# Blank rows written only behind each expert's last row, and the first layer's rows fetched during the channel stage

### Which function is being tuned?

```
x  = x + tanh(gate) * channel_attention(layernorm(x), ctx)     # 8 heads of 32 rows, softmax over 512 channels
x  = x + tanh(gate) * ffn(layernorm(x))                                  # 512 -> 1408 -> 512, weights rebuilt from 4-bit codes
x  = x + tanh(gate) * token_attention(layernorm(x), ctx)                 # 16 heads of 32, causal softmax
x  = x + tanh(gate) * moe(layernorm(x))                                  # shared expert + 2 of 8 experts per token
```

### What was edited?

- `REGION`, the rows kept for one expert in `sorted_dram`, goes from 2048 to 2176. The eight transfers of ScalarE go. SyncE writes 1024 blank rows behind the last region (for tiles past the last used one) at the start of attention(0), and, after group 3's `places`, 128 blank rows behind each expert's last row: VectorE copies the eight row numbers to integers, SyncE loads each into a register and issues one transfer of 129 KB at that address. It waits for all nine before the tile loads. The tile table is 8 wide where it was 7.
- `mix_dram` is laid out with the four items of a group next to each other, so a group's mixed rows are 128 pieces of 8 KB in one transfer; the inverse sums likewise. A group then takes 3 transfers instead of 17. `store_mix` writes 2 KB rows 32 KB apart.
- Within the channel stage SyncE now fetches the sums of groups 0, 1 and 2 (at g = 12, 19, 27), stores their inverses (16, 23, 31; VectorE inverts at 15, 22, 30), loads the mixed rows of groups 0 and 1 (17, 24), their inverse sums (19, 26) and group 0's x (21), all behind that g's own transfers. The rows go to parts of `experts`, free in this stage. GpSimd has no loads after its last item.
- In the tokens block SyncE issues: x of group 1, the sums of group 3, three transfers for group 2, then `v_ctx`, `k_t`, then waits for the last inversion (at the start of attention(0)), stores it, and writes the 1024 blank rows. GpSimd divides at c = 1 and 6, VectorE prepares group 1 from k = 2, normalizes it at k = 5 and 6, and prepares group 2 from k = 7.

```diff
-REGION = 2048
+REGION = 2048 + P
...
-    SUMS_AT = 12
+    SUMS_AT = (12, 19, 27)
+    INVERT_AT = (15, 22, 30)
+    BACK_AT = (16, 23, 31)
+    ROWS_AT = {17: 0, 24: 1}
+    INVERSE_AT = {19: 0, 26: 1}
+    X_AT = 21
...
-                sp.dma_start(dram["mix"][g // 2, g % 2], mixed[g % 2][:, :]).then_inc(mix_out[g % 2], 16)
+                sp.dma_start(dram["mix"][g % 2, :, g // 2, :], mixed[g % 2][:, :]).then_inc(mix_out[g % 2], 16)
...
-                if g == SUMS_AT:
-                    tokens.load_sums(sp, 0, sums)
-                if g == SUMS_AT + 5:
-                    tokens.store_inverse(sp, 0, sums)
+                if g in SUMS_AT:
+                    mix_stored(SUMS_AT.index(g) + 1)
+                    tokens.load_sums(sp, SUMS_AT.index(g), sums)
+                if g in BACK_AT:
+                    tokens.store_inverse(sp, BACK_AT.index(g), sums)
+                if g in ROWS_AT:
+                    tokens.load_rows(sp, ROWS_AT[g])
+                if g in INVERSE_AT:
+                    tokens.load_inverse(sp, INVERSE_AT[g])
+                if g == X_AT:
+                    tokens.load_x(sp, 0)
...
-            tokens.load_rows(pool, 0, tokens.first_in)
-            tokens.load_inverse(pool, 0, tokens.first_in)
...
+    def load_rows(self, sp, g):
+        rows = self.dram["mix"].rearrange("q (j r) b d -> (q j) r b d", j=4)[:, 0:16, self.group(g), :]
+        sp.dma_start(self.bufs[g][1].rearrange("p t d -> p (t d)"), rows.rearrange("h r b d -> h r (b d)")).then_inc(self.arrived(g), 16)
...
-            first.load_sums(sp, 1, sums)
-            load_group(1)
-            first.load_sums(sp, 2, sums)
+            first.load_x(sp, 1)
+            first.load_sums(sp, 3, sums)
+            first.load_rows(sp, 2)
+            first.load_inverse(sp, 2)
+            first.load_x(sp, 2)
             load_v(0)
             load_k(0, 0)
             load_k(0, 1)
-            load_group(2)
-            first.load_sums(sp, 3, sums)
+            first.store_inverse(sp, 3, sums)
+            sp.wait_ge(s["const2"], 3)
+            blank_rows(slice(E * REGION, E * REGION + 8 * P), 8)
...
-                    load_group(3)
+                    first.load_rows(sp, 3)
+                    first.load_inverse(sp, 3)
+                    first.load_x(sp, 3)
...
+            sp.wait_ge(s["ends_known"], 1)
+            for e in range(E):
+                end = sp.value_load(row_end[0:1, e:e + 1], min_val=0, max_val=E * REGION - P)
+                blank_rows(bass.ds(end, P), 1)
+            sp.wait_ge(T["blank_out"], 16 * (E + 1))
             sp.wait_ge(s["scattered"], 16 * 2 * TT * GROUPS)
...
-                if c in (4, 7):
-                    first.divide(pool, 1 + (c - 4) // 3)
-                if 5 <= c < 9:
-                    first.norm.rsqrt(pool, 1, c - 5)
+                if c in (1, 6):
+                    first.divide(pool, 1 + c // 6)
+                if 2 <= c < 6:
+                    first.norm.rsqrt(pool, 1, c - 2)
...
+                if g == GROUPS - 1:
+                    dve.tensor_copy(row_end[:, :], filled[0:1, :]).then_inc(s["ends_known"], 1)
...
-                if k in (2, 4):
-                    first.invert(dve, k // 2, sums)
-                n, m = (1, k - 5) if k < 8 else (2, k - 8)
-                if m >= 0:
+                n, m = (1, k - 2) if k < 7 else (2, k - 7)
+                if 0 <= m < 3:
...
-                if k in (8, 9):
-                    for t in ((0, 1), (2, 3))[k - 8]:
+                if k in (5, 6):
+                    for t in ((0, 1), (2, 3))[k - 5]:
                         first.normal(dve, 1, t)
...
-                    if g == 0 and k < 8:
-                        blank_rows(k)
```

More of the change, by code:

```diff
@@ L667, in store_mix, with mix_stored @@
                 sp.wait_ge(mix_used, g + 2)
-                sp.dma_start(dram["mix"][g // 2, g % 2], mixed[g % 2][:, :]).then_inc(mix_out[g % 2], 16)
+                sp.dma_start(dram["mix"][g % 2, :, g // 2, :], mixed[g % 2][:, :]).then_inc(mix_out[g % 2], 16)
+            def mix_stored(n):
+                for par in range(2):
+                    sp.wait_ge(mix_out[par], 64 * n)
             load_vt(0)
@@ L743, in _ @@
                     heads.ln_stats(dve, b, b % 2, b // 2)
-                if g == SUMS_AT + 3:
-                    tokens.invert(dve, 0, sums)
+                if g in INVERT_AT:
+                    tokens.invert(dve, INVERT_AT.index(g), sums)
                 reduces(g, 4, STEP)
@@ L928, in __init__ @@
         self.T, self.dram = T, dram
-        own = [rows[:, TT * i:TT * (i + 1), :] for i in range(3)]
         eighth = lambda i: T["experts"][:, 4096 * i:4096 * (i + 1)]
-        spare = [eighth(i).bitcast(F32).rearrange("p (t d) -> p t d", t=TT) for i in range(4)]
-        self.bufs = [own, [None, spare[0], spare[3]], [None, spare[1], spare[2]], [None, spare[0], spare[3]]]
+        spare = [eighth(i).bitcast(F32).rearrange("p (t d) -> p t d", t=TT) for i in range(6)]
+        self.bufs = [[rows[:, 0:TT, :], spare[0], spare[1]], [None, spare[2], spare[3]], [None, spare[0], spare[1]], [None, spare[2], spare[3]]]
+        self.first_in_place = spare[5]
         self.first_state = [T["experts"][:, 16384 + 2048 * i:16384 + 2048 * (i + 1)].bitcast(FP16).rearrange("p (k n) -> p k n", k=4) for i in range(2)]
@@ L944, in __init__, with group @@
         self.z1_done = sem("tok_z1_done")
+    def group(self, g):
+        return slice(g * self.TT, (g + 1) * self.TT)
     def load_sums(self, sp, g, sums):
         wait(sp, self.inv_out, g * 16)
-        rows = self.dram["mix"][g * self.TT:(g + 1) * self.TT].rearrange("b q (j r) m -> (b q j) r m", j=4)
-        sp.dma_start(sums[:, :], rows[:, 16, :].rearrange("h (c m) -> h c m", c=4)).then_inc(self.sums_in, 16)
+        rows = self.dram["mix"].rearrange("q (j r) b m -> (q j) r b m", j=4)[:, 16, self.group(g), :]
+        sp.dma_start(sums[:, :], rows.rearrange("h b (c m) -> h (b c) m", c=4)).then_inc(self.sums_in, 16)
     def invert(self, dve, g, sums):
@@ L1150, in keep, with blank_rows @@
                     sp.dma_start(dram["kept"][t], X[g][:, t, :]).then_inc(s["res_out"], 16)
-            def load_group(g):
-                first.load_rows(sp, g, first.group_in[g % 2])
-                first.store_inverse(sp, g, sums)
-                first.load_inverse(sp, g, first.group_in[g % 2])
-            first.load_sums(sp, 1, sums)
-            load_group(1)
-            first.load_sums(sp, 2, sums)
+            def blank_rows(at, n):
+                sp.dma_start(dram["sorted"][at].rearrange("(p r) c -> p r c", p=P),
+                             blank.bitcast(BF16).unsqueeze(1).to_broadcast([P, n, ROW])).then_inc(T["blank_out"], 16)
+            first.load_x(sp, 1)
[3 more added lines that the diff above has]
+            first.load_x(sp, 2)
             load_v(0)
```

60 lines of the change are left out of this document (24 added, 36 removed).

### What does the profiler show before the change?

The page is one execution under the profiler, slowest core; times in us unless marked ns, Lnnn a source line. Parts: engine busy times, 40 slices in busy tenths (PEclk is TensorE's granted clock), DMA queues, the critical chain, the costliest instruction groups (busy, mean ns, idle before and its releaser), DMA issues. The chain is left out here.

```text
span 1180.8 us, 20262 instructions
## 1 busy us (share of the span) xinstructions
PE 991.0 (84%) x7310; PEld 449.3 (38%) x7340; DVE 858.0 (73%) x1325; ACT 630.5 (53%) x1069; POOL 532.4 (45%) x744
## 2 busy tenths in 40 slices
PE   6698869999999997886687599899888996697993
PEld 3244512222222221242243245444444454453551
DVE  8989779999999996744575464697688746854553
ACT  6699638889888886931022134442443343252440
POOL 5600426767675653114523233454477534433550
PEclk9899959999999998999798898999899987668996
DMA  5030043545444346149049970711039502003437
GB/s 183 10 99 1 27 143 101 165 130 162 137 138 157 111 141 145 51 108 183 6 99 217 210 158 13 168 38 36 1 83 151 90 5 85 1 14 98 133 114 284
DMA packets 110440, 123.88 MB, mean 105 GB/s; under 512 B 17651, under 2 KB 85382, under 8 KB 110342
## 3 DMA queue, kind: packets, MB, share of 16 engines
q1 hardware_dynamic: 72230, 69.44, 21.5%
q0 software_dynamic: 20576, 35.18, 11.5%
q10 hardware_dynamic: 17536, 17.97, 7.9%
HBM read 75.57 MB, written 54.05 MB: 110 GB/s over the span
## 5 line engine op out<-in xcount | busy, mean ns | idle before, releaser
L737 DVE TENSOR_REDUCE maxima<-score_ps 128x2 f32<-128x1024 f32 x256 | 298.2, 1221 | 35.0 <-PE score_ps L775 34.5
L853 ACT ACTIVATE exp<-score_t_ps 128x512 f32<-128x512 f32 x512 | 278.4, 598 | 55.5 <-PE score_t_ps L793 44.9
L818 PE MATMUL mix_ps<-exp,weights_then_stacks 128*32 128x256 f32 x2048 | 173.6, 412 | 10.9 <-ACT mixed L867 10.9
L1244 POOL TENSOR_TENSOR masked<-masked,max 128x512 f32<-128x512 f32 x64 | 66.7, 1042 | 110.8 <-DVE max L1348 110.7
L1892 ACT ACTIVATE silu<-bank 128x512 f32<-128x512 f32 x44 | 26.2, 597 | 168.7 <-PE bank L1628 124.4
L775 PE MATMUL score_ps<-weights_then_stacks 48*128 48x512 f16 x512 | 102.3, 395 | 14.7 <-DMA weights_then_stacks<-pieces_dram 6.9
L793 PE MATMUL score_t_ps<-weights_then_stacks 49*128 49x512 f16 x512 | 101.7, 393 | 6.6 <-DMA weights_then_stacks<-maxima_rows 3.4
L818 PEld LDWEIGHTS mix_ps<-exp,weights_then_stacks 128*32 128x32 f32 x2048 | 56.9, 149 | 108.7 <-issue 51.7
L399 PE MATMUL nf_acc<-w_step,w_diag 128*128 128x512 bf16 (+1 forms) x264 | 59.3, 377 | 15.4 <-POOL w_diag L270 9.8
L1653 PE MATMUL bank<-w3T,tile_rows 128*128 128x512 bf16 x248 | 69.8, 379 | 0.7 <-issue 0.5
L1679 PE MATMUL bank<-ident,probs 128*128 128x128 f32 x256 | 46.6, 312 | 28.1 <-ACT probs L1913 18.5
(11 more groups left out here) (247 smaller groups left out, 2055.1 us busy)
## 6 DMA issues: line engine op xcount, KB each, us to landing
sorted_dram<-zeros ACTq DMA_DIRECT2D x8, 2193.0 KB, 32.0
weights_then_stacks<-pieces_dram SPq DMA_DIRECT2D x128, 96.0 KB, 2.3
mix_dram<-mixed SPq DMA_DIRECT2D x32, 256.0 KB, 2.4
pieces_dram<-tile_rows POOLq DMA_DIRECT2D x28, 256.0 KB, 2.8
experts<-in_e_w POOLq DMA_DIRECT2D x24, 256.0 KB, 5.4
w1T<-sorted_dram SPq DMA_DIRECT2D x39, 129.0 KB, 2.2
weights_then_stacks<-in_ctx_v SPq DMA_DIRECT2D x16, 256.0 KB, 3.5
v_ctx<-in_ctx SPq DMA_DIRECT2D x4, 1024.0 KB, 5.6
```

The source lines that it names most:

```text
L737: dve.tensor_reduce(both, sps[s % 2][:, :, :], AX, ALU.max).then_inc(s_used, 1)
L818: ins = pe.matmul(mix_ps[32 * j:32 * j + 2 * R, cols], vt[b % 2][:, t, :, 4 * (g % 2) + j], ex[2 * t + j % 2][:, j // 2, cols], start=(r = ...
L853: act.activation(ex[s][:, a, :], stp[u % BANKS][:, :], ACT.Exp, scale=0.25).then_inc(st_used, 1)
L1244: pool.tensor_tensor(m[:, :, :], m[:, :, :], top[u % 2][:, :].unsqueeze(2).to_broadcast([P, 4, P]), ALU.subtract).then_inc(s["shifted"], 1)
```

### What were the times without the change?

| | us |
|---|---|
| median of three runs | 1184.43 |
| the profiled execution, its own time | 1182.64 |
| its span (first to last instruction) | 1180.8 |
| channel stage | 148 to 513 |
| FFN of group 0 | 514 to 596 |
| attention(0), attention(1), attention(2), from L1880 to L1954 on ScalarE | 120.0, 91.1, 92.8 |
| tiles of the experts | 1070 to 1156 |

### What happened to the run time?

Run time went down by 3.9%.

The changed kernel takes 1137.51 us (median of four runs, 1135.13 to 1140.94) against 1184.24 for the kernel before in the same comparison (1183.9 to 1185.59): a ratio of 0.9606, 95% interval 0.9579 to 0.9632, or 46.7 us less. The profiled execution took 1136.99 us, 45.65 less than the one of before, where 53.2 were forecast. Bytes fell from 123.88 to 108.02 MB.

The account below looks back on a forecast made before the run. Different waits bound each stage: lumped loads, late divides, ScalarE's blank-row issues, final scatters. Gains 9.6 - 0.6 + 16.5 + 28.0 - 0.3 = 53.2 us gave 1129.4 profiled, 1131.2 median; range 1124 to 1148.

Parts of the forecast that it names:

- The total: Whole kernel: 53.2 us gained, median 1131.2 us; forecast given 76%, faster at all 96%.
- Channel stage, added: Channel stage: SyncE's five 1 MB loads fit, barely, into each period's free DMA time; 0.6 us lost, at most 16.
- first rival: Channel stage: spread loads still hold up TensorE's stacks, 3.2 us per MB, 16 us lost, time 1146.6; chance 10%.
- The lump removed: Channel stage: without GpSimd's 3 MB lump of loads, two long periods return to 10.29 us; 9.6 us gained.
- FFN of group 0: FFN of group 0: DMA waits and inversions go, two groups' preparation costs 7.4 us; 16.5 us gained (14.3 to 19.7).
- second rival: FFN of group 0: group 2's data still comes late for its divide; gain 50 down to 36, time up to 1148; 7%.
- the reading by which it ends only with the divide: FFN of group 0, upper bound: VectorE's pair ends only with GpSimd's divide, 4.8 us late per group instead of 3.7.
- Attention(0): Attention(0): ScalarE's eight blank-row issues and 17 of 18 MB go; 28.0 us gained (26.2 to 28.95).
- third rival: Attention(0) keeps its excess because something other than the blank rows makes it; gain 25, time 1159; chance 3%.
- The end: Before the first tile load: eight register-addressed 129 KB transfers, 1.27 us each or less; 0.3 us lost, bounds 0 and 3.
- The rival on the slower side: Before the first tile load: register-addressed transfers hold SyncE, 8.65 us each, 60.7 us lost, time 1191.6; chance 3%.
- cover by the scatters: Before the first tile load: group 3's scatters hide the eight blank transfers; without it the price would be 11 us.

Follow-up runs that it names:

- E9: The changed kernel itself, unaltered, run again on the chip of E10 and E11: 1139.94 us, ratio 0.9644.
- E2: E1's kernel with group 0's mixed rows loaded at g = 17 again, the other loads at even g: 1134.51 us, ratio 0.9625.
- E3: E1's kernel with group 1's rows and inverse sums at g = 23 and 25 instead of 24 and 26: 1134.02 us, ratio 0.9621.
- E5: E1's kernel with eight more register-addressed blank transfers, to a spare tensor, behind the eight: 1142.85 us, ratio 0.9649.
- E1: The changed kernel with group 0's rows, inverse sums and x at g = 18, 20, 22 instead of 17, 19, 21: 1134.74 us, ratio 0.9596.
- E10: E1's kernel, unaltered, run again on the chip of E9: 1134.06 us, ratio 0.9601.
- E11: The changed kernel with group 0's three loads cut into six halves, at g = 17 to 22: 1140.27 us, ratio 0.9653.
- E4: E1's kernel with the blank rows back on ScalarE, eight transfers of 2322 KB in attention(0), none by SyncE: 1153.12 us, ratio 0.9766.
- E6: E1's kernel with VectorE's preparation of groups 1 and 2 one step later in the FFN: 1127.75 us, ratio 0.9519.
- E8: E1's kernel with group 1's divide moved into the channel stage and group 2's preparation from k = 8: 1123.95 us, ratio 0.9506.
- E12: E2's kernel with group 0's rows at g = 17 issued by ScalarE from its own queue instead of SyncE's: 1143.8 us, ratio 0.9687.

### Why was the prediction right and where it failed?

**The total** was right in sign and inside the range, 6.3 us above the forecast in the median. The range was narrower than the prediction's own bounds, however: with its 16 us for the loads the least gain is 9.6 - 16 + 14.3 + 26.2 - 3 = 31, a time of 1153 us, and not 41 and 1143.

**The step that failed** is "Channel stage, added": "it fits, barely", and so 0.6 us. The loads did hold up the stacks that TensorE waits for, as its first rival says, and the price was wrong: 9.1 us in the profile, of them 8.7 from g = 18 to 21, where E9 had 8.5. The fit was made with the mean over the stage, 57% of 10.29 us free. The periods of before are not alike. Busy time by stretch of the kernel before, two periods of the maxima:

```profile
347.45:357.74 10.29, 9.74 (x100) 3.02 (x98) 9.33 (x9) 9.20 (x18) 6.91 (x9) 1.00 0.61 200
357.74:368.03 10.29, 9.74 (x100) 3.02 (x98) 9.75 (x10) 9.20 (x18) 5.71 (x13) 1.00 0.30 90
```

At odd g, with GpSimd's stores and loads, 39% or 4.0 us are free; at even g 70% or 7.2. A load estimated at 5.1 us fits the second and not the first. In bytes: 200 GB/s over 10.29 us and another 1.05 MB are 3.1 MB, 13 us at the 237 GB/s that the changed kernel reached from 350 to 357; at even g 2.0 MB, 8.3 us. Of the five loads three stood at odd g.

The experiments bear this out in the main and not in each load. Over the changed kernel, E2, E3 and E9, six of nine loads at odd g cost 3.9 to 5.5 us each in the two periods behind them, and three cost 0 to 0.3: x at g = 21 both times, and E3's inverse sums at g = 25. At even g most cost 0 to 1.6, and one in E5 3.1 (periods of 11.76 and 11.88). Moving group 0's loads to even g gave back 7.0 us of the stage in E1 and 5.9 us of the median in E10. The share of a phase doesn't settle the size either. Half a megabyte (0.25 of a period) on top of 0.61 fits, and E11 still lost 2.6 and 1.7 us behind its first two halves at odd g; E3's rows met a phase whose share before was 0.44 (409.2 to 419.5), would have fitted, and cost 4.1. What spares x, and what bursts inside a period do, stores of pieces that land late among them, stays open. The first rival named this stall and priced it evenly, 3.2 us each for five loads; measured are 4.25 and 4.42 for two and 0, 0 and 0.45 for the other three.

**What it costs is more than the wait.** Direct waits were 3.3 us of the 8.7; behind each pause stands a stretch at a lower granted clock, and behind the first TensorE was busy nearly throughout it. That the clock makes up the whole rest is argued, not shown.

**The lump removed** was right to 0.1 us. **FFN of group 0** was right: 16.8 for 16.5, long steps of 6.91 ("some 7"), and no divide waited for DMA, which disposes of the second rival. The start-up of 1.3 us and the pair of 3.4 beside a divide held to within 0.01 us. No run brings the waits for DMA back, so that their absence made the gain is read from the trace alone. The pair ended at 528.63, 1.1 us before the divide's last tile, so the reading by which it ends only with the divide is excluded. The Trainium skill's rule (SBUF — State Buffer, Who interferes with whom) is not thereby contradicted: the divide is four instructions, and VectorE's two may have come between them, which no row here tells apart. The 41.6 is not a constant, however: E3, E5, E9 and E1 needed 43.3, 44.6, 45.8 and 46.6 for the same instructions, with stretches at a lower clock.

**Attention(0)** was right: 28.2 for 28.0. E4 shows that the blank rows make 23.6 us of it, which disposes of the third rival, by which the excess would have stayed; for the other 4.6 no run shows a cause. The two parts, ScalarE held at its issues and the DMA engines at their ceiling, were not separated. ScalarE's waits on "issue" speak for the first.

**The end** was right: 1.19 us per transfer where at most 1.27 was given, 0.1 us lost for 0.3 (0.7 by E1 against E4). The rival on the slower side needed 7.7 us per transfer. E5 shows that the forecast's reason, cover by the scatters, is the true one.

**Missed and small**: experts(1) lost 0.65 us. It wasn't looked into.

**A better version** came from the second half of the FFN's price. E6 and E8 show that most of it, priced at 7.4 us for two groups, was not needed: with the pair one step later, or the divide earlier, the stage spans 36.9 to 37.7 instead of 41.6. E8 is 13.56 us below the changed kernel in the medians, on another chip, and 1% in the ratios.

### What carries over to other kernels?

Before transfers are spread over a periodic stage, read the DMA share of every phase of its period, not of the stage: a megabyte cost 0 to 1.6 us in one phase (3.1 once) and mostly 3.9 to 5.5 in the next. The share told which phase was the worse one and not what a load would cost there, so the periods have to be measured. Another queue was no protection; another moment mostly was. Work that is added behind an existing wait costs nothing as long as it ends before that wait does, which is a count of issues times their pitch; and placing a VectorE pair one step later, so that it no longer waits for GpSimd's pass over the same data, was worth 4 us here.

### What did the runs show that was not expected?

- A short stall was followed by a lower granted clock of TensorE: 0.84 and 0.81 from 363 to 382 around and behind a wait of 1.9 us, and in E12, behind one of 7.66 us, 0.50 from 362 to 370, the lower of its two levels (1.2 and 2.4 GHz). Busy time by stretch of E12, whose first row has no TensorE work at all:

```profile
356.00:362.00 6.00, 0.00 (x0) 0.00 (x0) 0.00 (x0) 0.00 (x0) 0.00 (x0) 0.57 0.62 169
362.00:366.00 4.00, 3.84 (x24) 0.88 (x24) 1.78 (x2) 1.22 (x3) 0.00 (x0) 0.50 0.18 71
366.00:370.00 4.00, 4.00 (x29) 0.70 (x24) 2.47 (x3) 2.60 (x5) 0.00 (x0) 0.50 0.33 98
```

- The same FFN took 41.6 us in some executions and 43.3 to 46.6 in others, at granted clocks down to 0.68. This helped to hide in the medians of E1 to E3 what the periods showed plainly; E9 and E10, side by side, brought it out.
- Chips differ by more than the smaller terms of the forecast: the kernel before had medians of 1180.79 to 1184.48 us in these comparisons. A blank-row transfer of about 2.2 MB landed in 32.0 us in the kernel before and in 28.7 in E4, on another chip; whether the chip makes that difference isn't shown.
